# Moving the dt chain and the input's split of a Mamba-2 block into the phase before it, through DRAM

### What does this kernel compute?

```python
xn = layernorm(u)
# branch s (Mamba-2, chunks; 16 heads of 64, state 128)
zxbcdt = xn @ W_in                           # 512 x 2320: z 1024, x 1024, B 128, C 128, dt 16
z, xBC = zxbcdt[..., :1024], zxbcdt[..., 1024:2304]
dt = softplus(zxbcdt[..., -16:] + dt_bias)
xBC = silu(causal_conv4(xBC) + conv_b)       # 4 taps over time, per channel
A = -exp(A_log)
# per chunk: A_cum = cumsum(A * dt); Lm = exp(A_cum[l] - A_cum[s]) for s <= l
y = ssd(x * dt, A * dt, B, C) + x * D        # within the chunk by Lm, from before by the state
y = y * silu(z); y = y * rsqrt(mean(y * y) + eps) * norm_w
s = y @ W_out
# branch f (RWKV channel mix)
xr, xk = mix of xn and the token before it, by mu_r and mu_k
f = sigmoid(xr @ W_r.T) * (square(relu(xk @ W_k.T)) @ W_v.T)
out = u + s * silu(f)
```

### What was edited?

- The dt chain leaves the second phase. The first phase, which has the transposed input at hand, projects dt for 512 tokens, does softplus, sums and exponentials once per tile, and stores dt, the sums by column, the growths, the chunk's decay and dt times the tail's decay (`decs`), and the sums as rows (`cum_rows`).
- The spread matmuls are gone: a DMA that repeats each row over 128 partitions loads the sums of 8 heads into the place where the decay matrix is made, 512 KB a time, four times per tile.
- The high and low part of the input are made in the first phase and stored as two arrays, with 4 columns of zeros ahead of each sequence. The second phase loads 260 columns per tile and rounds both parts.
- The convolution needs no carried edges: each projection covers 260 columns, and the taps on VectorE read it from PSUM, so a projection's bank is free when its taps are done and no longer when ScalarE has copied it. The copy on ScalarE and the edge copies on GpSimd are gone.
- The first phase writes the norm in place (`xn = u`), keeps 4 instead of 8 mixed slices, two instead of four tanh slices, and uses its transpose banks (`ps_t`) for the dt chain too.
- The second phase's loop has two tiles per turn; `decs` goes to two buffers.

```diff
# first phase, TensorE
+            def project_dt(n, first_tile):
...
+                pe.wait_ge(xslo_done, (n + 1) * KD)
+                for k in range(KD):
+                    nc.tensor.matmul(ps_t[0][0:2 * N_HEAD, :], w_dt[:, k, :], xs_hi[:, k, :], start=(k == 0), stop=False)
+                    last = nc.tensor.matmul(ps_t[0][0:N_HEAD, :], w_dt[:, k, 0:N_HEAD], xs_lo[:, k, :], start=False,
+                                            stop=(k == KD - 1))
+                last.then_inc(dt_done, 1)
...
+            def sums(n):
+                pe.wait_ge(a_set, n + 1)
+                for c in range(C):
+                    last = nc.tensor.matmul(ps_t[0][0:N_HEAD, c * P:(c + 1) * P], decay_in[:, c, :], tri[:, :],
+                                            start=True, stop=True)
+                last.then_inc(cumr_done, 1)
...
             def turn(n, first_tile=False):
                 pe.wait_ge(xn_done, (n + 1) * C)
                 for k in range(KD):
+                    if not first_tile and k == 1:
+                        pe.wait_ge(chunk_set, n)
+                        pe.wait_ge(tail_set, 2 * n - 1)
...
             def body(n, first_tile, last_tile):
                 pe.wait_ge(lo_done, n * 2 * KD + KD)
                 for m in range(KD):
+                    if m == 2:
+                        project_dt(n, first_tile)
...
+                dt_columns(n, first_tile)
                 pe.wait_ge(lo_done, (n + 1) * 2 * KD)
                 for c in range(C):
...
+                    if c == 1:
+                        sums(n)
+                    if c == 2:
+                        turn_sums(n)
+                last_sums(n)
                 if not last_tile:
                     turn(n + 1)
# first phase, VectorE
                 squares(n, first_tile)
+                softplus(n, first_tile)
+                tails(n, first_tile)
                 if not last_tile:
                     mix(n + 1, "k", between={2: lambda: gated(n, 0)})
# first phase, GpSimd
             with pool.Fori(0, N - 1) as n:
                 norm(n + 1)
+                keep_decays(n)
+                fold_tail(n)
                 edge_and_diff(n + 1)
+                x_low(n + 1)
# second phase, sync
+            def load_cum(n, i):
+                sp_.dma_start(lm[:, i, :, :].rearrange("p m l -> p (m l)"), cum_unit(n, i))\
+                    .then_inc(S[f"cum_loaded{i}"], 16)
...
+                if not last_tile:
+                    for i in range(4):
+                        sp_.wait_ge(S["diag_done"], 4 * n + i + 1)
+                        load_cum(n + 1, i)
# second phase, ScalarE
-                nc.scalar.activation(raw[:, q % 2, N_TAP - 1:], proj_ps[q % 2][:, 0:T], ACT.Copy)\
-                    .then_inc(S["raw_done"], 1)
...
+                for g in range(4 * r, 4 * r + 4):
+                    at = h * HALF + g
+                    nc.scalar.activation(lm[:, i, g, :], lm[:, i, g, :], ACT.Relu,
+                                         bias=dec[b][:, c, D_CUM, at:at + 1], scale=-1.0).then_inc(S["relu_done"], 1)
# second phase, VectorE
-            def low(n, c):
-                dve.wait_ge(S["xhi_done"], n * C + c + 1)
-                v = slice(c * P, (c + 1) * P)
-                nc.vector.tensor_tensor(x_lo[:, :, v], x[:, :, v], x_hi[:, :, v].bitcast(F32), ALU.subtract)\
-                    .then_inc(S["xlo_done"], 1)
...
-                nc.vector.scalar_tensor_tensor(acc[:, q % 2, :], raw[:, q % 2, t:t + T], taps[:, j, t:t + 1],
+                nc.vector.scalar_tensor_tensor(acc[:, q % 2, :], proj_ps[q % 2][:, t + 1:t + 1 + T], taps[:, j, t:t + 1],
                                                acc[:, q % 2, :], ALU.mult, ALU.add).then_inc(S["tap_done"], 1)
# second phase, TensorE
+            def project(n, b, q, first_tile):
                 if q >= 2:
-                    pe.wait_ge(S["acc_done"], n * NT + q - 1)
+                    pe.wait_ge(S["tap_done"], (n * NT + q - 1) * 3)
...
-            def spread(n, first):
-
-                if first:
-                    pe.wait_ge(S["relu_done"], (n * N_HEAD + first) * C)
-                else:
-                    pe.wait_ge(S["chunk_set"], n + 1)
-                    pe.wait_ge(S["tail_set"], 2 * n + 1)
-                for h in (first, first + 1):
-                    nc.tensor.matmul(cum_ps[:, (h % 2) * T:(h % 2 + 1) * T],
-                                     pick[:, h:h + 1].to_broadcast([LO + N_HEAD, P]), cum_parts[:, :],
-                                     start=True, stop=True).then_inc(S["cumb_done"], 1)
```

More of the change, by code:

```diff
@@ L12 @@
 LN_EPS = 1e-5
+D_INNER, D_STATE, N_HEAD, HEAD, N_TAP = 1024, 128, 16, 64, 4
+RMS_EPS = 1e-5
+W_X = D_INNER
+W_DT = 2 * D_INNER + 2 * D_STATE
+W_ALL = W_DT + N_HEAD
+HALO = 4
+N_DEC = 5
+D_DT, D_CUM, D_GROW, D_CHUNK, D_DT_TAIL = range(N_DEC)
 def apart(eng, passed):
@@ L73, in ffn_phase @@
         f2 = tr
-        tg = sb("tg", [P, C, DM])
-        g4 = tg
+        g4 = tr
+        tg = sb("tg", [P, 2, DM])
+        xs_hi = sb("xs_hi", [P, KD, T], F32R)
+        xs_lo = sb("xs_lo", [P, KD, T], F32R)
+        w_dt = sb("w_dt", [P, KD, 2 * N_HEAD], F32R)
+        both = sb("both", [2 * N_HEAD, N_HEAD])
+        zeros = sb("zeros", [P, KD, HALO])
+        dt_raw = dt_[0:2 * N_HEAD, 0, :]
+        cum_row = dt_[0:N_HEAD, 0, :]
+        sp = sb("sp", [P, 5, C * N_HEAD])
+        decay_in = sb("decay_in", [P, C, N_HEAD])
+        tail = sb("tail", [P, C, N_HEAD])
+        dec = sb("dec", [P, C, N_DEC, N_HEAD])
+        dtb, head_par = ahead.dtb, ahead.head_par
         ps_t = [ps("ps_t0"), ps("ps_t1")]
@@ L114, in ffn_phase @@
         x_stored = sem("x_stored")
+        guard_stored = sem("guard_stored")
+        xshi_done = sem("xshi_done")
+        xslo_done = sem("xslo_done")
+        wdt_hi_set = sem("wdt_hi_set")
+        wdt_loaded = sem("wdt_loaded")
+        wdt_set = sem("wdt_set")
+        dtb_set = sem("dtb_set")
+        neg_exp = sem("neg_exp")
+        neg_set = sem("neg_set")
+        dt_done = sem("dt_done")
+        dtraw_done = sem("dtraw_done")
+        dtt_done = sem("dtt_done")
+        sp_act = sem("sp_act")
+        sp_step = sem("sp_step")
+        dt_set = sem("dt_set")
+        a_set = sem("a_set")
+        cumr_done = sem("cumr_done")
+        cumrows_done = sem("cumrows_done")
+        rows_stored = sem("rows_stored")
+        cumt_done = sem("cumt_done")
+        cum_set = sem("cum_set")
+        grow_set = sem("grow_set")
+        last_done = sem("last_done")
+        chunk_set = sem("chunk_set")
+        tail_set = sem("tail_set")
+        taild_set = sem("taild_set")
+        kept = sem("kept")
+        dttail_set = sem("dttail_set")
+        dec_stored = sem("dec_stored")
         pool_passed = sem("pool_passed")
+        pe_passed = sem("pe_passed")
+        sp_passed = sem("sp_passed")
         dve_passed = sem("dve_passed")
-        w_raw = {"k": kr[:, :, :], "r": tr[:, :, :], "v": tg[:, :, :]}
+        w_raw = {"k": kr[:, :, :], "r": tr[:, :, :], "v": ahead.w_in_raw[:, :, 0:DM]}
+        w_dt_raw = tg[:, 0, 0:KD * N_HEAD].rearrange("p (k h) -> p k h", k=KD)
         W_SRC = {"r": w_r, "k": w_k, "v": w_v}
@@ new lines, in _, with store_x, store_rows, store_dec @@
+        def _(sp_):
+            def store_x(n):
+                sp_.wait_ge(xslo_done, (n + 1) * KD)
+                apart(sp_, sp_passed)
+                sp_.dma_start(x_tile(xh_cols, n), xs_hi[:, :, :].bitcast(F32)).then_inc(x_stored, 16)
+                sp_.dma_start(x_tile(xl_cols, n), xs_lo[:, :, :].bitcast(F32)).then_inc(x_stored, 16)
+            def store_rows(n):
+                sp_.wait_ge(cumrows_done, n + 1)
+                sp_.dma_start(row_tile(n), cum_row.rearrange("h (c l) -> h c l", l=P)).then_inc(rows_stored, 16)
+            def store_dec(n):
+                sp_.wait_ge(dttail_set, n + 1)
+                apart(sp_, sp_passed)
+                sp_.wait_ge(kept, 2 * (n + 1))
+                sp_.dma_start(decs[bass.ds(n, 1), :, :].rearrange("n p d -> (n p) d"),
+                              dec[:, :, :, :].rearrange("p c q h -> p (c q h)")).then_inc(dec_stored, 16)
+            sp_.dma_start(u[:, :, :], u_tile(0)).then_inc(u_loaded, 16)
+            for n in "krv":
+                sp_.dma_start(w_raw[n], W_SRC[n].rearrange("(o p) c -> p o c", p=P)).then_inc(w_loaded[n], 16)
+            sp_.dma_start(w_dt_raw, w_in.rearrange("(k p) n -> p k n", p=P)[:, :, W_DT:]).then_inc(wdt_loaded, 16)
+            load_small(sp_)
+            sp_.dma_start(mu["r"][:, :], column(mu_r), allow_slow_non_contiguous=True).then_inc(mu_loaded, 16)
+            sp_.dma_start(mu["k"][:, :], column(mu_k), allow_slow_non_contiguous=True).then_inc(mu_loaded, 16)
+            sp_.wait_ge(turned, KD)
+            sp_.dma_start(u[:, :, :], u_tile(1)).then_inc(u_loaded, 16)
+            sp_.wait_ge(w_turned, 3 * KD)
+            load_weights(sp_)
+            sp_.wait_ge(consts_set, 5 + n_batch)
+            for b in range(n_batch):
```

(154 more changed lines are left out.)

785 lines of the change are left out of this document (359 added, 426 removed).

### What did one profiled run look like?

One profiled execution on the slowest core, in us unless ns is written; L12 is line 12 of the kernel. 1 busy time (PEld: TensorE's weight loads), 2 busy tenths in 40 slices (PEclk: granted clock), 3 DMA queues, 4 the chain that ended last, 5 costly groups with the idle time before them and its releaser, 6 DMA issues.

```text
span 2729.8 us, 49514 instructions
## 1 busy us (share of the span) xinstructions
PE 2601.9 (95%) x14450; PEld 2085.0 (76%) x14450; DVE 2087.6 (76%) x4285; ACT 1432.8 (52%) x3548; POOL 955.2 (35%) x1533
## 2 busy tenths in 40 slices
PE   6999999996999999999999999999999999999998
PEld 5777777775777777777777777777777777777776
DVE  4677666666888888788878777888888888788886
ACT  4555555545555555555555555555555555555554
POOL 2122222212333444443333333334334444433333
PEclk9999999997999999999999999999999999999999
DMA  5122222212011000010000000000110000100000
GB/s 194 70 84 92 77 92 92 87 52 77 17 40 37 31 31 31 33 36 31 31 31 31 31 31 31 31 31 32 40 44 31 31 31 31 38 31 31 31 24 32
DMA packets 76415, 127.81 MB, mean 47 GB/s; under 512 B 7780, under 2 KB 24164, under 8 KB 75876
## 3 DMA queue, kind: packets, MB, share of 16 engines
q1 hardware_dynamic: 76388, 127.48, 13.3%
HBM read 77.14 MB, written 50.33 MB: 47 GB/s over the span
## 4 chain that ended last, share of the span: by engine, by line
PE 55%; DVE 12%; issue 6%; ACT 2%; POOL 1%; DVEq 0%; ACTq 0%; POOLq 0%
PE s_proj L1288 18%; PE s_off_ps L1288 10%; PE s_diag_ps L1288 6%; PE s_diag_ps L1377 4%; PE s_state_ps L1288 3%; PE s_cum_ps L1328 3%; DVE ahead_w_in_raw L1039 3%; PE s_turn L1390 2%; PE s_state_ps L1361 2%; DVE ahead_w_in_raw L1076 2%; PE s_turn L1306 2%; DVE ahead_w_in_raw L1071 2%; DVE s_x_tok L1080 2%; ACT ahead_w_in_raw L864 1%; PE s_off_ps L1353 1%
## 5 line engine op out<-in xcount | busy, mean ns | idle before, releaser
L1039 DVE SCALAR_TENSOR_TENSOR ahead_w_in_raw<-s_raw,ahead_taps,ahead_w_in_raw 128x256 f32<-128x256 f32 x960 | 480.5, 500 | 208.7 <-ACT ahead_w_in_raw L864 197.0
L1288 PE MATMUL s_proj<-s_x_hi,s_w_hi 128*128 128x256 f32 x1280 | 380.6, 297 | 0.0
L1288 PE MATMUL s_proj<-s_x_lo,s_w_hi 128*128 128x256 f32 x1280 | 362.3, 283 | 0.0
L1288 PE MATMUL s_proj<-s_x_hi,s_w_lo 128*128 128x256 f32 x1280 | 360.8, 282 | 0.0
L703 POOL TENSOR_TENSOR s_raw<-s_edges,s_keep_now 128x3 f32<-128x3 f32 x320 | 90.4, 287 | 703.5 <-DVE ahead_w_in_raw L1039 696.6
L886 ACT ACTIVATE ahead_w_in_raw<-s_cum_ps,s_cum 128x128 f32<-128x128 f32 x1024 | 292.8, 377 | 66.7 <-PE s_cum_ps L1328 66.7
L1377 PEld LDWEIGHTS s_diag_ps<-ahead_w_in_raw 128*128 128x128 f32 x2048 | 248.6, 192 | 48.7 <-issue 45.9
L1288 PEld LDWEIGHTS s_proj<-s_x_hi,s_w_hi 128*128 128x128 f32 x1280 | 243.5, 190 | 6.6 <-issue 0.4
L1288 PEld LDWEIGHTS s_proj<-s_x_lo,s_w_hi 128*128 128x128 f32 x1280 | 243.7, 190 | 1.3
L1288 PEld LDWEIGHTS s_proj<-s_x_hi,s_w_lo 128*128 128x128 f32 x1280 | 243.3, 190 | 0.0
L1377 PE MATMUL s_diag_ps<-ahead_w_in_raw 128*128 128x96 f32 (+1 forms) x2048 | 242.4, 271 | 0.0
(11 more groups left out here) (209 smaller groups left out, 6855.0 us busy)
## 6 DMA issues: line engine op xcount, KB each, us to landing
f_u<-in_L_attn_u SPq DMA_DIRECT2D x16, 1024.0 KB, 5.3
x_cols<-f_xt SPq DMA_DIRECT2D x16, 1024.0 KB, 4.2
s_x<-x_cols SPq DMA_DIRECT2D x32, 512.0 KB, 3.7
s_gate<-gate_rows SPq DMA_DIRECT2D x32, 512.0 KB, 4.1
s_residual<-in_L_attn_u SPq DMA_DIRECT2D x32, 512.0 KB, 4.9
out<-s_gate SPq DMA_DIRECT2D x31, 512.0 KB, 2.7
gate_rows<-f_tg SPq DMA_DIRECT2D x15, 1024.0 KB, 4.3
ahead_w_in_raw<-in_L_attn_W_in SPq DMA_DIRECT2D x4, 1160.0 KB, 11.3
```

The source lines that it names most:

```text
L1039: nc.vector.scalar_tensor_tensor(acc[:, q % 2, :], raw[:, q % 2, t:t + T], taps[:, j, t:t + 1], acc[:, q % 2, :], ALU.mult, ALU.add).then_ ...
L1288: last = nc.tensor.matmul(out, a(k), b(k), start=(k == 0 and j == 0), stop=(k == blocks - 1 and j == 2))
```

### What were the times without the change?

| | us |
|---|---|
| time, median of 3 runs (lowest, highest) | 2735.89 (2731.68, 2738.19) |
| the profiled execution's own time | 2731.51 |
| its span in the profile | 2729.8 |
| TensorE matmul busy | 2601.9 (95%) |
| VectorE busy | 2087.6 (76%) |
| ScalarE busy | 1432.8 (52%) |
| GpSimd busy | 955.2 (35%) |
| mean granted TensorE clock | 0.992 of full |

### What happened to the run time?

Change in run time: +1.4%.

| | before | after |
|---|---|---|
| time, median (lowest, highest), us | 2735.89 (2731.68, 2738.19) | 2774.46 (2772.80, 2777.23) |
| ratio to before, 95% interval | | 1.0144 [1.0126, 1.0161] |
| span of the profiled execution | 2729.8 | 2771.0 |

The account below looks back on a forecast made before the run. The prediction took TensorE to bound both phases: 2736 us before, less 215 us in the second phase, plus 150 us in the first phase and at the start, gives 2671 us, range 2600 to 2742.

Parts of the forecast that it names:

- 6.7 us for each of 32 tiles: 215 us off: Second phase: a tile of 64.5 us was to get 6.7 us shorter, 215 us over 32 tiles.
- The mechanism that was forecast: Second phase: spreads, dt matmuls and small sums leave TensorE (5.8 us a tile); VectorE loses low part and softplus.
- TensorE bounds both phases: Both phases: TensorE the limit; in a second-phase tile of 64.5 us the chain runs on it for about 48.
- 9 us a tile, 145 us in all, and 5 us at the start: First phase: added matmuls (1.9 and about 1.7 us) and waits, about 9 us for each of 16 tiles; start 5.
- The wait that was forecast ahead of the sums: First phase: softplus of some 16 dependent steps can start only after the squares; about 3 us a tile.
- The other wait: First phase: transposes wait for the chunk's decays and, through GpSimd's tail product, for the edge; about 2.5 us a tile.
- 150 back: First phase: 145 us over 16 tiles and about 5 us at the start, added to the time.
- The slower side that was named: First phase's serial chain costs 14 us a tile, VectorE holds second-phase tiles at 60 us or more; 2755 us; slower 0.17.

### Why was the prediction wrong?

The prediction was 2671 us, faster, in the range 2600 to 2742; it came to 2774 us.

**The main cause: the kernel after is slower because the first phase grew by 165 us, and the second phase's saving did not outweigh it because each of the 14 turns of its two-tile loop stopped VectorE for 4 to 6 us to fetch instructions.** With the second phase written out, and nothing else changed, the time was 2690.7 us, 1.5% faster than the kernel before (ratio 0.9846 [0.9829, 0.9862]); with the loop it is 1.4% slower. With VectorE's part of the second phase alone written out it was 2696.6 us, so it is VectorE's fetch, not ScalarE's or TensorE's.

**The step that failed: "6.7 us for each of 32 tiles: 215 us off", the gain of the second phase.** The loop's new form, two tiles per turn, stood in the change and got no term. From one tile to the next, where no turn lies between, the time went from 64.5 to 58.4 us, 6.1 us less, near the forecast. Each of the 14 turns cost 63.8 - 58.4 = 5.4 us, 76 us in all, so the 31 intervals from tile to tile gave 1998.5 - 1884.7 = 114 us; the start and the end of the second phase added 10: 124 us. Written out, the intervals gave 1998.5 - 1804.2 = 194 us, start and end about 9: 203 us, against 215 forecast. So the size was nearly right without the turns; the 6.7 us were a little high. The mechanism that was forecast (fewer matmuls on TensorE, a shorter queue on VectorE) fits, but no run takes the two apart. "TensorE bounds both phases" holds less than before: from the third to the 31st tile the chain of waits lay on TensorE for 48.4 us of a tile and on VectorE for 9.8 us in the kernel before, and in the written-out one for 26.7 and 22.2 us.

**What a turn costs on the way.** VectorE stands for 3.7 to 5.9 us; behind it TensorE waits for VectorE's low part of `y` (the input of the output projection), and then runs at half its pace for a while. TensorE's waits for it from start to end in the kernel after (us in total, times, longest), and from 820 to 2690 us with the second phase written out:

```profile
PE s_off_ps L1379 <- DVE s_y_lo L1269: 53.5, 15, 4.5
...
PE s_off_ps L1378 <- DVE s_y_lo L1268: 2.5, 1, 2.5
```

In the turn at 1837 us TensorE had stood for 3.3 us; the granted clock then was 0.50, the lower level (1.2 GHz), and was 1.00 (2.4 GHz) again in the rest of the turn. The two stretches in the kernel after (the granted clock is the third number from the end):

```profile
1842.90:1849.70 6.80, 5.50 (x13) 4.34 (x14) 3.35 (x8) 2.36 (x5) 0.74 (x2) 0.50 0.00 0
1849.70:1965.00 115.30, 108.77 (x656) 90.48 (x655) 85.82 (x172) 61.71 (x149) 37.78 (x34) 1.00 0.25 84
```

So a stop on an engine that is not the busiest one reached the end through a wait, and TensorE paid for it a second time in its clock. In two of the 14 turns the clock did not fall, and those were the shortest intervals across a turn, 61.0 and 61.2 us.

**The first phase: right in size, wrong in place.** The forecast was that the dt chain (projection, softplus, sums and exponentials of dt) adds matmuls and two waits, 9 us a tile, 145 us in all, and 5 us at the start. Measured: 47.4 against 36.9 us a tile, 165 us from the first to the last product of the phase, and 0.6 us at the start. Without the dt chain the phase took 617.8 instead of 751.0 us, 133 us less, and stayed 32 us over the kernel before; the forecast gave the split of the input into a high and a low part, and the rest of the change, no time at all. The two numbers are not shares of the 165 us, though, because without the chain TensorE meets a wait of 1.7 us a tile that lies hidden with it. TensorE's timeline of one tile, 47.4 us from 515.4 us on, has all of the 10.5 us at places of the chain (k, r and v products are the phase's three projections, in this order):

| what, in one tile | us |
|---|---|
| eight dt matmuls over 512 columns | 1.9 |
| wait ahead of the turn of dt into columns (not forecast) | 2.2 |
| columns, sums, their transposes, last sums | 2.5 |
| r products at the lower clock (not forecast) | 1.8 |
| wait for the chunk's decays, the tail and the edge in the transpose | 1.9 |
| pauses in the r products | 0.2 |

The wait that was forecast ahead of the sums (about 3 us, for the softplus) did not come: VectorE finished the sums' input (`decay_in`) at 537.6 us, and TensorE came to the sums, straight from the products before them, at 539.1 us. Another wait stood two groups of r products earlier:

```profile
528.33 0.39 PE L676 MATMUL f_ps_k<-f_xk_hi,f_wk_lo 128*128 128x512 f32 x1
530.81 1.03 PE L696 MATMUL f_ps_t<-f_both,f_dt 32*128 32x16 f32 x8 [2.09 <-ACT f_dt L393]
531.77 0.50 PE L676 MATMUL f_ps_r<-f_wr_hi,f_xr_hi 128*128 128x512 f32 x1
...
532.93 0.63 PE L676 MATMUL f_ps_r<-f_wr_hi,f_xr_hi 128*128 128x512 f32 x1
533.35 0.63 PE L676 MATMUL f_ps_r<-f_wr_lo,f_xr_hi 128*128 128x512 f32 x1
```

ScalarE copies the rows of dt in its queue behind the second rounded square, and VectorE comes late to the squares, after the mix, the statistics and two gates. Before, TensorE went straight on to the r products at this place and the delay was hidden; the turn of dt into columns made TensorE wait for it. After this wait and eight matmuls of 32 rows, the r products are 0.43 us apart. From the third tile to the fifteenth this happened in ten of 13; the other three, in which the clock stayed at 1.00, took 45.3 us instead of 47.4 or more. The granted clock of three stretches, ahead of the wait, behind it and later:

```profile
526.00:528.50 2.50, 2.50 (x12) 1.87 (x10) 2.25 (x9) 0.03 (x1) 1.60 (x2) 1.00 0.00 0
532.20:535.40 3.20, 3.20 (x9) 2.52 (x8) 2.86 (x10) 1.50 (x4) 0.00 (x0) 0.50 0.00 0
535.70:540.00 4.30, 4.30 (x23) 3.15 (x22) 1.61 (x8) 1.90 (x3) 0.00 (x0) 1.00 0.00 0
```

The other wait was forecast at about 2.5 us, by the right path (decays, tail, GpSimd's edge), and made the transposes 1.9 us longer than before. Its two pieces, where one of 0.30 us stood in the kernel before:

```profile
547.54 0.66 PE L667 MATMUL f_ps_t<-ident,f_u 128*128 128x128 f32 x4 [0.45 <-DVE f_tail L593]
549.68 1.14 PE L667 MATMUL f_ps_t<-ident,f_u 128*128 128x128 f32 x8 [1.48 <-ACT f_xt L366]
```

**The sum.** Forecast: 215 off, 150 back. Measured: 124 off (203 without the turns), 165 back. The largest error is the 79 us between these two, the turns; it decided the sign.

**The slower side that was named** (14 us a tile in the first phase, and a second phase held at 60 us or more) was priced at 2755 us, near the measured time, but by luck: the first phase took 10.5 us more a tile, only the tiles at a turn exceeded 60 us, and the conditions as named do not add up to it (2736 + 16 x 14 + 5 - 32 x 4.5 = 2821 us).

### What carries over to other kernels?

A loop's body has a price at the branch: count the instructions of each engine in one turn, before and after a change, and look in the trace for idle time with no releaser on the first instruction of a turn and for packets on the instruction queues that repeat with it. When a chain is moved into another phase, cost the copies and the queue positions that come with it, and look for each new wait at the place in the other engine's queue where its input is made, not where the longest computation stands. Here the move pays only with a second phase that does not fetch at each turn.

### What did the runs show of the hardware?

- With 328 VectorE records per turn of a loop VectorE stopped at every turn, with packets on its instruction queue (4.3 to 6.5 us from the branch to the next control instruction); with 200 it did not (0.3 us), nor did ScalarE with 280 in the same loop as the 328.
- The length of the stop does not follow the count: two tiles per turn of the kernel before, 392 VectorE records, stopped it for 2.8 to 3.1 us, and leaving out code of the first phase shortened it to 3.5 to 5.4 us with the second phase's program unchanged.
- In the kernel before with two tiles per turn TensorE stopped for 3.5 to 5.0 us at the branch in its first six turns, with packets on q8 until then, and not in the eight after them (0.3 us, no packets); the tiles at the six turns took 7 us more than those at the eight.
- After a wait of 1.6 to 2.1 us and eight matmuls of 32 rows, TensorE's granted clock was 0.50 for 3.4 us in ten of 13 tiles of the first phase; its matmuls over 512 columns were 0.43 us apart instead of 0.23.
- A tap of 256 columns on VectorE that reads the projection from PSUM took 477 ns on average, against 500 ns from SBUF (medians 476 and 479 ns): no loss.
